# Tiles made of every fourth row instead of runs of eight rows, in a degree-normalised adjacency product

**Trace summary.** The page is one execution under the profiler, slowest core; times in us unless marked ns, Lnnn a source line. Parts: engine busy times, 40 slices in busy tenths (PEclk is TensorE's granted clock), DMA queues, the critical chain, the costliest instruction groups (busy, mean ns, idle before and its releaser), DMA issues.

```text
span 394.5 us, 4403 instructions
## 1 busy us (share of the span) xinstructions
PE 371.9 (94%) x1664; PEld 305.0 (77%) x1664; DVE 240.9 (61%) x469; ACT 118.4 (30%) x212; POOL 31.6 (8%) x59
## 2 busy tenths in 40 slices
PE   6979999799999999698999999999999999999993
PEld 6867887587888778586888888888888888888882
DVE  1588837767687993756749915735454444555554
ACT  3546701236223312232156521222212222112210
POOL 1000001420065200152000000000000000000000
PEclk9999999899999999899999999999999999999998
DMA  7999999999999939860011000310011111111102
GB/s 216 337 345 230 204 206 228 211 202 204 231 228 203 209 52 218 181 160 1 2 27 53 1 2 1 108 53 27 28 53 53 55 53 54 55 53 53 51 28 83
DMA packets 43220, 46.94 MB, mean 119 GB/s; under 512 B 1600, under 2 KB 34368, under 8 KB 41280
## 3 DMA queue, kind: packets, MB, share of 16 engines
q1 hardware_dynamic: 43200, 46.67, 51.3%
HBM read 42.47 MB, written 4.19 MB: 118 GB/s over the span
## 4 chain that ended last, share of the span: by engine, by line
PE 75%; DMA 10%; DVE 7%; SPq 4%; ACT 2%; issue 1%; DVEq 0%; ACTq 0%
PE bank L962 15%; PE bank L961 15%; PE bank L960 15%; PE bank L912 10%; PE bank L906 9%; PE bank L909 9%; DMA strip<-in_adj 5%; SPq L265 3%; DMA AT<-in_adj 3%; DMA col<-in_adj 3%; DVE strip L560 2%; DVE AT L557 1%; PE bank L879 1%; DVE SL L616 1%; ACT SH L394 1%
## 5 line engine op out<-in xcount | busy, mean ns | idle before, releaser
L960 PE MATMUL bank<-UH,ATH 128*128 128x512 f32 x256 | 99.6, 389 | 0.0
L961 PE MATMUL bank<-UL,ATH 128*128 128x512 f32 x256 | 99.6, 389 | 0.0
L962 PE MATMUL bank<-UH,ATL 128*128 128x512 f32 x256 | 99.6, 389 | 0.0
L912 PE MATMUL bank<-ZH,SL 128*128 128x512 f32 x232 | 92.2, 397 | 5.7 <-DVE SL L616 5.7
L909 PE MATMUL bank<-ZL,SH 128*128 128x512 f32 x232 | 92.0, 396 | 2.8 <-DVE ZL L622 2.8
L906 PE MATMUL bank<-ZH,SH 128*128 128x512 f32 x232 | 91.8, 396 | 0.6 <-DVE part L634 0.6
L794 DVE TENSOR_TENSOR ATL<-AT,ATH 128x512 fp32r<-128x512 f32 x64 | 41.4, 688 | 72.1 <-ACT ATH L429 72.1
L429 ACT ACTIVATE ATH<-AT 128x512 fp32r<-128x512 f32 x64 | 36.9, 623 | 84.5 <-PE bank L962 80.7
L912 PEld LDWEIGHTS bank<-ZH,SL 128*128 128x128 f32 x232 | 44.4, 191 | 17.2 <-DVE SL L616 8.1
L560 DVE SCALAR_TENSOR_TENSOR strip<-strip,AT 128x2048 f32<-128x2048 f32 (+1 forms) x19 | 37.1, 1955 | 32.0 <-DMA strip<-in_adj 24.2
L960 PEld LDWEIGHTS bank<-UH,ATH 128*128 128x128 f32 x256 | 48.1, 188 | 10.0
(11 more groups left out here) (53 smaller groups left out, 210.6 us busy)
## 6 DMA issues: line engine op xcount, KB each, us to landing
strip<-in_adj SPq DMA_DIRECT2D x15, 1024.0 KB, 12.2
AT<-in_adj SPq DMA_DIRECT2D x24, 512.0 KB, 10.3
XZ<-in_x SPq DMA_DIRECT2D x18, 256.0 KB, 8.5
xr<-in_x SPq DMA_DIRECT2D x16, 256.0 KB, 2.7
out<-outr SPq DMA_DIRECT2D x16, 256.0 KB, 2.0
col<-in_adj SPq DMA_DIRECT2D x3, 1024.0 KB, 10.0
col<-in_adj SPq DMA_DIRECT2D x4, 256.0 KB, 5.3
strip<-in_adj SPq DMA_DIRECT2D x4, 256.0 KB, 5.9
```

The costliest lines, as they stand in the source:

```text
L912: nc.tensor.matmul(banks[b][:, :], wl, ZH[zs][:, :], start=False, stop=stop).then_inc(prod_done, 1)
L960: nc.tensor.matmul(bank[:, :], wh, UH[:, k, :], start=opens and n == 0, stop=False)
L961: nc.tensor.matmul(bank[:, :], wh, UL[:, k, :], start=False, stop=False)
L962: last = nc.tensor.matmul(bank[:, :], wl, UH[:, k, :], start=False, stop=ends)
```

**Timings so far.**

- time, two executions: 390.91 and 393.07 us, median 391.99 us
- span of the profiled execution, first to last instruction: 394.5 us
- TensorE matmul busy: 371.9 us, 94%
- VectorE (DVE) busy: 240.9 us, 61%
- ScalarE (ACT) busy: 118.4 us, 30%
- GpSimd (POOL) busy: 31.6 us, 8%
- DMA moved: 46.94 MB, mean 119 GB/s
- mean granted TensorE clock: 0.987

**Reference program.**

```python
def adjacent_mat(adj):
    adj = adj + jnp.eye(adj.shape[0], dtype=adj.dtype)
    deg = jnp.sum(adj, axis=1)
    dinv = jnp.where(deg > 0, deg ** (-0.5), 0.0).astype(adj.dtype)
    return dinv[:, None] * adj * dinv[None, :]

adj_n = adjacent_mat((A + A.T) * 0.5)     # A = adj
y = (adj @ adj_n) @ x                     # the coefficient matrix is adj as well
out = layernorm(x + y)                    # over the last axis, eps 1e-5
```

**Change tried.** R, the number of neighbouring rows in a run, goes from 8 to 1. All views are built from R, so that nothing else in the text of the kernel differs. A tile of a group is now rows k, k + 4, k + 8 and so on. Its rows in AT, which were runs of eight elements with a step of 32 elements, are now single elements with a step of four elements (16 bytes): for the transposes in place, for the sums of rows, and for the pieces that ScalarE and VectorE split into ATH and ATL. The sorted copies from a strip to SH and SL read the strip in order and write element by element into four places by turns, 128 elements apart (256 where the whole half is sorted), where they wrote runs of eight. A strip's load takes rows of 8 KB at every fourth row, a load of x rows of 2 KB, where it took eight neighbouring rows at a time.

```diff
 LN_EPS = 1e-5
 TWICE_DEG_MIN = 2e-34
 Q = 32
-R = 8
+R = 1
```

**Outcome.** The kernel now needs 10.8% more time.

With runs of one row the kernel took 434.28 us (two executions, 432.96 and 435.6) against 391.99: the ratio is 1.108, 95% interval 1.097 to 1.119, slower. The profiled execution spans 433.8 us, with a mean granted TensorE clock of 0.96. All products are still there and all bytes (46.94 MB); what grew is VectorE's busy time, from 240.9 to 314.4 us, ScalarE's, from 118.4 to 160.8, and GpSimd's, from 31.6 to 62.8.

The account below looks back on a forecast made before the run. VectorE and TensorE were taken as both nearly full up to about 185 us, then TensorE as setting the pace. Of 71 us more VectorE work, about 38 reach the end, on about 392 us: 430 us, range 391 to 452.

Parts of the forecast that it names:

- That a single element from each 16 bytes is dearer on VectorE: VectorE's stepped turns, row sums and sorted copies: each element costs between 1.03 ns and twice that, twice being likelier.
- the way to the other side: Stepped elements on VectorE still go at 1.03 ns each, time stays about 392 us; within 2% was given 0.30.
- The price: VectorE ahead of 185 us: stepped elements at twice 1.03 ns, 71 us more in all.
- the sum: VectorE's added time ahead of 185 us: turns 25, row sums 25, sorted subtractions of steps 4 to 27 21, together 71 us.
- How much of it reaches the end: Of VectorE's 71 us more ahead of 185 us, about 38 us reach the end.
- VectorE's 42 us of free time: VectorE's idle time between 30 and 180 us, which could swallow most of that much of the 71 us at best.
- Nothing is added in the second stage: Second stage: subtractions cost VectorE about 1.1 us more per half, but TensorE's 24 products take 5.4 us, so nothing is added.

**Why the prediction was right, and where its terms were off.**

The kernel went from 391.99 to 434.28 us (ratio 1.108, 1.097 to 1.119). The main cause is VectorE's price for an element that it takes or puts without a neighbour: turns (transposes of 32 x 32 blocks in place) of 1024 elements went from 1221 to 2035 ns, the subtractions into SL that sort 1024 elements from 1212 to 1975 ns, and VectorE's work in the first stage, the product with adj_n, where TensorE waits for it, grew by 56 us. With only the loads and the second stage stepped, the kernel took 386.4 us; with ScalarE's sorted copies to SH stepped as well, and VectorE's first stage still in runs of eight, 390.1 us. So the stepped accesses of the first stage cost 48 us, of which 44 come with VectorE's own, and the spread loads gave back about 5. The forecast of 430 us, in a range from 391 to 452, had the mechanism, but it came within 4 us by luck in its sizes, which were off in both directions:

- **That a single element from each 16 bytes is dearer on VectorE**: right, and shown; the way to the other side, that such elements still go at 1.03 ns each, did not come true. With runs of two neighbours in place of one, the row sums took 2290 ns and the turns 1234 ns, as with runs of eight, and the kernel 386.1 us. So neither the jumps nor the permutation cost, but the lack of a second neighbour; whether two elements within the same 16 bytes that are not neighbours would do was not tried. The Trainium skill, "SBUF — State Buffer", section "Door 1: The DMA port swizzle", says that two accesses to one 16-byte line are needed for full bandwidth; the trace agrees, with row sums of 2290 ns at two and 3825 ns (median) at one.
- **The price**: mis-sized. The forecast took twice the 1.03 ns of an element, an upper bound that no row held, and so 71 us more; measured are 0.73 to 0.79 ns more on VectorE, about 1.75 times, in all 56 us. That includes 3 us for the subtractions of the first and last four steps, which the sum left out. Reading stepped, writing scattered or both at once (the turns) cost nearly the same.
- **How much of it reaches the end**: mis-sized, and the step that failed most. The forecast let VectorE's 42 us of free time swallow 33 of 71 us and 38 come through, a figure that it set between 71 - 42 = 29 and 71 and did not work out; measured are 48 for 56, of which ScalarE's slower copies may be up to 4. The free time could not be filled: VectorE was busy for only 169 of the 200 us from 30 to 230, and 15 of the 31 idle us (as many as with the first stage in runs) ended with ScalarE's ZH, which needs a factor for the tile's rows (dinv) that goes by way of GpSimd. There an instruction on one element per partition took up to 5.86 us and ended with VectorE's row sum. The forecast had not looked at GpSimd. With GpSimd's three small instructions per tile moved to VectorE the changed kernel took 421.3 us, 13 less, and VectorE was busy for 184 of the 200 us, while the same move in the kernel before changed nothing (ratio 1.000, 0.994 to 1.005). The Trainium skill, "SBUF — State Buffer", section "Who interferes with whom", says that a VectorE instruction with two SBUF inputs contends with a GpSimd instruction that reads SBUF, over ports that one of them holds as an exclusive lock; the trace agrees, 90.62 against 90.56 us at the two ends, and here GpSimd was held over three VectorE instructions in a row.
- **The loads**: not in the sum, and they changed in the helpful direction. Strips (128 rows of adj) whose rows lie four apart landed after 7.5 us in the median instead of 12.2, and with these loads and the stepped second stage alone the kernel took 386.4 us (ratio 0.988, 0.981 to 0.995).
- **Nothing is added in the second stage**: right. Its subtractions went from 688 to 972 ns, and the stage still took 173.9 us from its first product to its last, as before.
- **ScalarE**: not in the sum. Its sorted copies of 1024 elements went from 1054 to 2061 ns, which alone cost at most some 4 us (390.1 against 386.4, little more than the spread between executions); undone together with VectorE's sorted subtractions it gave back 20.7 us.

The price was 15 us too high, the part that the free time swallows 25 us too high (33 against 8), and the loads gave back the 5 us that the sum did not have: these nearly cancelled. The parts measured by undoing (13 us, 20.7 us) overlap and are not to be added up. The granted clock, which over 30 to 230 us was 0.92 in the changed kernel and 1.00 with the first stage in runs and the loads spread, has a share: for the same 1664 products TensorE was busy for 386.1 us against 369.8, so that 16 of the 49 us between the two profiled spans (433.8 and 384.4) lie in slower products and 33 in idle time. Whether the kernel would have been faster at the full clock was not tried; a slower product may fill time in which TensorE would have waited.

**What to carry to other kernels.**

When a layout is free to choose, keep at least two fp32 neighbours together in every on-chip view: here runs of two cost VectorE nothing (2290 against 2291 ns) and runs of one cost about 1.75 times per element. Before counting an engine's idle time as room, look at what ends each gap: time spent waiting for a round trip through another engine absorbed little work here, and the round trip grew where that engine was held. Layout of the rows in DRAM and layout on chip are two questions, and in this kernel they had opposite answers.

**What the runs showed of the hardware that was not expected.**

Each of the two engines came to nearly the same pace on stepped elements: VectorE from 1.03 to about 1.8 ns, ScalarE from (1054 - 622) / 512 = 0.84 to (0.84 + 1007 / 1024 =) 1.8 ns, so that ScalarE loses more. A 16-byte step (turns, row sums) and a scatter 512 or 1024 bytes apart (sorted copies) cost VectorE alike, 0.73 to 0.79 ns. A strip of 1 MB in rows of 8 KB landed in 12.2 us with runs of eight rows, 6.4 with runs of two and 7.5 with single rows; why was not tried. In the changed kernel TensorE had no product between 69.95 and 75.58 us, and the granted clock then fell to half, the lower of its levels (1.2 GHz): products that had taken 0.39 us took 0.77 to 0.80 (rows: us, TensorE's busy time and products, granted clock, DMA share, GB/s).

```profile
70.00:75.00 5.00, 0.00 (x0) 1.00 0.65 165
75.00:80.00 5.00, 3.30 (x6) 0.51 1.21 204
```
